# Source one-hots of the count strips on ScalarE, and SAGE's block product between the halves of a group's sums

**Profiler page.** How to read it: one execution, slowest core, us unless ns; L and a number is a source line. 1 busy time by engine, 2 the same in 40 slices (tenths; PEclk the granted TensorE clock), 3 DMA queues, 4 the chain that set the end, 5 groups by cost and what they waited for, 6 DMA issues and landing times. The chain is left out here.

```text
span 3129.8 us, 63626 instructions
## 1 busy us (share of the span) xinstructions
PE 2392.8 (76%) x17775; PEld 1893.2 (60%) x17775; DVE 1961.7 (63%) x5997; ACT 816.2 (26%) x1904; POOL 1682.8 (54%) x1779
## 2 busy tenths in 40 slices
PE   8788888887466556656667665677777699999998
PEld 6454444444455555545555554556666488888887
DVE  3688888886655555567888886788888421111222
ACT  3466676775000000001111111111111321111100
POOL 0677666661577777767777774777777300000000
PEclk9899999998677787778898887899989799999999
DMA  7898778772233333334444442443344222323332
GB/s 239 253 274 255 238 234 237 237 238 83 80 109 111 110 110 111 109 90 120 123 128 129 129 127 76 123 121 119 116 122 122 79 94 94 105 95 104 105 121 88
DMA packets 185889, 435.23 MB, mean 139 GB/s; under 512 B 43235, under 2 KB 89689, under 8 KB 185817
## 3 DMA queue, kind: packets, MB, share of 16 engines
q0 software_dynamic: 93184, 272.74, 29.7%
q1 hardware_dynamic: 89034, 158.35, 15.7%
q10 hardware_dynamic: 3600, 3.28, 0.3%
HBM read 390.51 MB, written 43.70 MB: 139 GB/s over the span
## 5 line engine op out<-in xcount | busy, mean ns | idle before, releaser
L834 POOL DMA_INDIRECT gath<-h_table,idx_slot x1248 | 1226.3, 983 | 371.4 <-issue 348.3
L1394 PE MATMUL banks<-onehot,gath 128*128 128x128 f32 x4992 | 799.6, 327 | 561.8 <-DMA gath<-h_table,idx_slot 531.9
L1394 PEld LDWEIGHTS banks<-onehot,gath 128*128 128x128 f32 x4992 | 741.9, 235 | 626.1 <-DMA gath<-h_table,idx_slot 472.7
L1597 PE MATMUL banks<-gath,misc 128*128 128x256 bf16 x1875 | 515.4, 275 | 0.0
L1597 PE MATMUL banks<-acc,misc 128*128 128x256 bf16 x2500 | 417.8, 276 | 8.6 <-DVE gath L2277 3.2
L2130 DVE TENSOR_SCALAR gath<-w_qkv 128x400 bf16<-128x400 f32 x800 | 281.5, 422 | 0.0
L1597 PEld LDWEIGHTS banks<-acc,misc 128*128 128x128 bf16 x2500 | 243.4, 98 | 49.0 <-DVE gath L2277 13.6
L832 POOL DMA_INDIRECT rh<-kv_table,idx_slot x208 | 216.9, 1043 | 99.0 <-issue 53.8
L832 POOL DMA_INDIRECT gath<-kv_table,idx_slot x208 | 213.4, 1026 | 95.1 <-issue 58.5
L1922 DVE TENSOR_SCALAR onehot<-iota_f,rel,ew_pad 128x128 f32<-128x128 f32 x832 | 225.0, 358 | 33.2 <-DVE x_rows L2105 19.0
L2013 DVE TENSOR_TENSOR acc<-acc,banks 128x256 f32 x156 | 64.7, 415 | 272.5 <-PE banks L1394 263.5
(11 more groups left out here) (239 smaller groups left out, 3400.2 us busy)
## 6 DMA issues: line engine op xcount, KB each, us to landing
misc<-counts SPq DMA_DIRECT2D x75, 800.0 KB, 4.3
counts<-misc SPq DMA_DIRECT2D x25, 800.0 KB, 3.8
gath<-h_table,idx_slot POOLq DMA_INDIRECT x1248
rh<-in_dst_rows SPq DMA_DIRECT2D x106, 128.0 KB
w_qkv<-in_ef_t SPq DMA_DIRECT2D x106, 128.0 KB
q_win<-q_table SPq DMA_DIRECT2D x210, 64.0 KB
rh<-mask_dram SPq DMA_DIRECT2D x424, 8.0 KB
kv_table<-onehot SPq DMA_DIRECT2D x25, 256.0 KB, 2.2
```

Source lines behind the costliest of these rows:

```text
L834: pool.indirect_dma_start(row_slot[:, k, t, :], None, source, row_index).then_inc(gath_done[k][t // HALF], 16)
L1394: last = nc.tensor.matmul(banks[:, 3 * k + c, 0:P], row_slot[:, k, t, c * P:(c + 1) * P], onehot[:, k, t, :], start=(t == 0), stop=(t == T ...
L1597: last = nc.tensor.matmul(banks[:, slot, 0:D], c_slot[:, slot, c, :], parts[n % 2][j][:, c, :], start=(c == 0 and j == 0), stop=(c == NB - ...
```

**Starting point.**

| what | value |
| --- | --- |
| time of the profiled execution | 3131.74 us |
| its span | 3129.8 us |
| PE busy | 2392.8 us (76%) |
| DVE busy | 1961.7 us (63%) |
| POOL busy | 1682.8 us (54%) |
| ACT busy | 816.2 us (26%) |
| source one-hots on DVE, into `gath`, L2127 | 131.0 us, 600 of 303 ns |
| key one-hots on DVE, L2130 | 281.5 us, 800 of 422 ns |
| strip copies on ACT, L1045 | 89.8 us, 200 of 500 ns |

**Computes.**

```python
x = _layernorm(x + _L0_gnn_ref(...))     # attention: softmax over the edges of a node
# L1, GCN: two hops, then a product
for _ in range(2):
    msg = segment_sum(norm[:, None] * h[src], dst); h = 0.5 * msg + 0.5 * x
x = _layernorm(x + relu(h) @ W.T + b)
# L2, SAGE: one hop, then a product
agg = segment_sum(feat[src] * eweight, dst)
x = _layernorm(x + concatenate([agg / deg, feat]) @ W.T + b)
# L3: three hops, each h = norm * segment_sum((h * norm)[src], dst)
x = _layernorm(x + relu(result))
```

**Change tried.** VectorE no longer makes the source one-hots. ScalarE makes them as relu(1 - |src - iota|): eight activations with Abs, a wait for them, and two with Relu in place, four tiles at a time. In its order they come first in the steps without a block, and behind the staging of the block in the others; the second strip's stand ahead of the square root. TensorE waits for `src_ready` ahead of a strip. Besides, TensorE's sums of the step's second group are cut into two halves of four tiles; in SAGE the block's product stands between them, in the other hops `turn_back`. In SAGE ScalarE turns the block ahead of a strip's copy, and VectorE normalizes the block ahead of adding the second group's sums. ScalarE's loop over the steps with strips ends one step later.

```diff
--- before.py
+++ after.py
@@ -1034,6 +1034,22 @@
                     nc.scalar.activation(h_rows[:, bass.ds(b, 1), :].rearrange("p a d -> p (a d)"), banks[:, B_TURN, UP], ACT.Copy,
                                          scale=scale(NORM, b)).then_inc(u_ready, 1)
 
+                def src_onehots(q, i, k):
+
+                    n = BUILDS.index(q) * NG
+                    calls = i * 2 + (n + k)
+                    tile0 = [act.value_load(tile0_i[0:1, bass.ds(calls * 2 + j, 1)], min_val=0, max_val=NT - ST) for j in range(2)]
+                    wait(act, strip_done, calls)
+                    for j in range(2):
+                        for t in range(ST):
+                            last = nc.scalar.activation(oh_src[k][j][:, t, :], iota_f[:, :], ACT.Abs, scale=-1.0,
+                                                        bias=src_lo[:, bass.ds(tile0[j] + t, 1)])
+                    last.then_inc(src_far, 1)
+                    act.wait_ge(src_far, calls + 1)
+                    for j in range(2):
+                        last = nc.scalar.activation(oh_src[k][j], oh_src[k][j], ACT.Relu, scale=-1.0, bias=ONE)
+                    last.then_inc(src_ready, 1)
+
                 def strip_copy(q, i, k):
 
                     n = BUILDS.index(q) * NG
@@ -1103,17 +1119,27 @@
                     def early(i):
                         if not isinstance(i, int) or i:
                             strip_copy(q, i - 1, 1)
+                        src_onehots(q, i, 0)
+                        src_onehots(q, i, 1)
                         strip_copy(q, i, 0)
 
                     def late(i):
                         b = i - LAG
                         static = isinstance(i, int)
+                        building = q in BUILDS and (not static or i < last_strips)
                         stage_block(q, b)
+                        if building:
+                            src_onehots(q, i, 0)
+                        if q == PASS_SAGE:
+                            turn_block(q, b)
                         if q in BUILDS and (not static or i <= last_strips):
                             strip_copy(q, i - 1, 1)
-                        turn_block(q, b)
+                        if q != PASS_SAGE:
+                            turn_block(q, b)
+                        if building:
+                            src_onehots(q, i, 1)
                         roots(q, b)
-                        if q in BUILDS and (not static or i < last_strips):
+                        if building:
                             strip_copy(q, i, 0)
                         finish_rows(q, b)
                         if q == PASS_SAGE and not (isinstance(b, int) and b == 0):
@@ -1124,7 +1150,7 @@
                         with act.Fori(1, LAG) as i:
                             early(i)
                     peeled = LAG + 1 if q == PASS_SAGE else LAG
-                    looped = last_strips - 1 if q in BUILDS else NG // 2
+                    looped = last_strips if q in BUILDS else NG // 2
                     for i in range(LAG, peeled):
                         late(i)
                     with act.Fori(peeled, looped) as i:
@@ -1382,11 +1408,16 @@
                     last.then_inc(win_done, 1)
 
                 def group_sums(q, g, k, i):
+                    half_sums(q, g, k, i, 0)
+                    half_sums(q, g, k, i, 1)
+
+                def half_sums(q, g, k, i, part_no):
                     h = pass_no(q)
-                    pe.wait_ge(oh_ready, g + (NG * h + 1))
-
-                    pe.wait_ge(evac_done, g + (NG * h + 1))
-                    for t in range(TG):
+                    if part_no == 0:
+                        pe.wait_ge(oh_ready, g + (NG * h + 1))
+
+                        pe.wait_ge(evac_done, g + (NG * h + 1))
+                    for t in range(part_no * HALF, (part_no + 1) * HALF):
                         half, t_half = t // (TG // 2), t % (TG // 2)
                         if t_half == 0:
                             gathered(pe, k, half, i, h)
@@ -1395,6 +1426,8 @@
                                                     start=(t == 0), stop=(t == TG - 1))
                         if t == TG // 2 - 1:
                             last.then_inc(half_read, 1)
+                    if part_no == 0:
+                        return
                     last.then_inc(grp_done, 1)
                     if q == PASS_GCN1:
 
@@ -1465,6 +1498,7 @@
 
                     n = BUILDS.index(q) * NG
                     pe.wait_ge(oh_strip, i * 2 + (n + k + 1))
+                    pe.wait_ge(src_ready, i * 2 + (n + k + 1))
 
                     pe.wait_ge(strip_out, i * 2 + (n + k + 1))
                     for j, bank in enumerate(STRIP_BANKS):
@@ -1543,9 +1577,13 @@
                         turn_rows(q, b)
                         if q in BUILDS and (not static or i <= last_strips):
                             strip(q, i - 1, 1)
-                        group_sums(q, i * 2 + 1, 1, i)
+                        half_sums(q, i * 2 + 1, 1, i, 0)
+                        if q == PASS_SAGE:
+                            product(q, b)
                         turn_back(q, b)
-                        product(q, b)
+                        half_sums(q, i * 2 + 1, 1, i, 1)
+                        if q != PASS_SAGE:
+                            product(q, b)
                         if q in BUILDS and (not static or i < last_strips):
                             strip(q, i, 0)
 
@@ -2122,9 +2160,6 @@
                         last = V.scalar_tensor_tensor(key_tile[:, k, j * ST:(j + 1) * ST], dstrip[:, bass.ds(tile0[j], ST)],
                                                       strip_no[:, bass.ds(s * 2 + j, 1)], key1[:, bass.ds(tile0[j], ST)], ALU.is_equal, ALU.mult)
                     last.then_inc(key_done, 1)
-                    for j in range(2):
-                        for t in range(ST):
-                            V.tensor_scalar(oh_src[k][j][:, t, :], iota_f[:, :], src_lo[:, bass.ds(tile0[j] + t, 1)], None, ALU.is_equal)
                     dve.wait_ge(key_done, s + 1)
                     for t in range(2 * ST):
                         last = V.tensor_scalar(oh_key[k][:, t, :], key_iota, key_tile[:, k, t:t + 1], None, ALU.is_equal)
@@ -2234,8 +2269,11 @@
                             prepare(q, i * 2 + 2, 0, i + 1)
                         if builds:
                             strip_onehots(q, i, 1)
+                        if q == PASS_SAGE:
+                            norm_step(q, b)
                         add_sums(q, i * 2 + 1, 1)
-                        norm_step(q, b)
+                        if q != PASS_SAGE:
+                            norm_step(q, b)
 
                     start = chain_total(chain)
                     size = LINKS[q]
```

**Estimate beforehand.** The prediction took GpSimd's gathers to set the pace while neighbour rows are gathered. It summed 10 us from faster gathers and 3 and 1 us at the ends of SAGE and GCN2 to 14 us less: 3122 us, range 3102 to 3140.

**Outcome.** Change in run time: -0.73%.

The changed kernel takes 3109.71 us (median of 6 runs, 3102.45 to 3111.94), the one before 3135.56 us in the same measurement (3123.34 to 3140.68). The ratio is 0.9927, with a 95% interval of 0.9908 to 0.9945: by the ratio some 23 us less, while the two medians lie 25.9 us apart. The profiled execution has a span of 3110.1 us, 19.7 us under the one before.

The account below looks back on a forecast made before the run.

Parts of the forecast that it names:

- That GpSimd's gathers set the pace, and VectorE slows them: In GCN2 and SAGE: GpSimd's gathers set the pace; VectorE's strip work lengthens each by 23 to 37 ns.
- The term of 10 us for the pace: Gathers of GCN2 and SAGE: taking source one-hots off VectorE gives back 40% of 25 us, 10 us.
- The ends, 3 and 1 us: Hop ends: SAGE's product between the sums' halves saves about 3 us; GCN2's earlier turn about 1 us.
- ScalarE's square root behind a strip of one-hots: Slower case: VectorE waits for the root, TensorE falls behind, gathers stall 1 us a double step: 3175 us; slower, chance 0.10.
- The 10 us of slack: Gathers in the hops: some 10 us of slack against the stall behind ScalarE's late square root.

Follow-up runs that it names:

- The two parts alone: Two runs against the kernel before: only ScalarE making the source one-hots, 3117.05 us; only the new order of TensorE's sums and VectorE's norm, 3121.67 us.

**Why the prediction was right, and where its sum was not.**

**The outcome.** The forecast was 3122 us, 14 us less, in a range of 3102 to 3140: 10 us from faster gathers in the second GCN hop (GCN2) and SAGE, 4 us from the ends of these hops. The kernel took 3109.71 us against 3135.56, by the ratio 0.73% less (0.55% to 0.92%). In the traces the gathers gave 18.1 us and the ends 4.7 us. The path and the direction were right and one term was 8 us too small; that the measured time lies in the range all the same is owed to the range's width.

The main cause: before, VectorE made the short source one-hots (128x128) of a strip directly ahead of its long key one-hots (128x400). Some gathers of GpSimd then waited for a whole run of eight key one-hots: six in the trace before (2.1 to 3.5 us instead of 0.95), none after. These six are 12.9 of the 18.1 us by which the two stretches of gathers shrank. With the source one-hots kept on VectorE and only moved behind the key one-hots, the long gathers vanished as well, and the kernel took 0.55% less (3115.19 us against 3131.79); made twice ahead of them, there were 34 long gathers, and the kernel took 3.0% more.

**That GpSimd's gathers set the pace, and VectorE slows them: right.** The pauses between gathers stayed the issue's own before and after. ScalarE, which now makes the one-hots, doesn't touch them: after the change a gather mostly beside its one-hots with VectorE idle takes 946 ns (27 gathers), and one with both idle 952 ns (57). With VectorE made to do the source one-hots again in their old place, for nobody, five long gathers came back in the trace, and 12.7 of the 18.1 us.

**The term of 10 us for the pace: mis-sized, and for a wrong reason.** It took the source one-hots' share of VectorE's strip work, 40%, of the 25 us by which gathers were longer than in a hop without strips, and one gather of 1.05 us beside them for typical. The share is itself too large: it adds up the 0.28 us that one source one-hot lasts, but eight overlap and end after some 1.7 us, so that they fill about 3.2 of 9.6 us of strip work in a step of the loop. That matters little. The stretches of gathers in GCN2 and SAGE shrank by 18.1 us. Over all gathers before, those mostly beside source one-hots took 0.97 us, those beside key one-hots 1.04 (without the long ones), and those with VectorE idle 0.95. So the ordinary slowing comes mostly from the key one-hots, which stayed: gathers beside them still take 1.03 us after the change, and all ordinary ones together gave back just 3.1 us of their time above 0.95 us. What the sum lacked was the six long gathers. They showed in the maximum of the gathers' durations, 3496 ns beside a median of 949. Of the windows whose means the sum used, GCN2's (307 gathers, 996 ns) holds three of them, which make 18 of its 37 ns over the first hop's 959; SAGE's (982 ns) holds none of SAGE's two.

**How the long gathers come about.** Three traced kernels have VectorE's source one-hots once, right ahead of the key one-hots: the one before, the one with only the new order of TensorE and VectorE, and the changed one with source one-hots made again on VectorE for nobody. They hold 6, 8 and 5 long gathers. All 19 start between 0.60 us ahead of a run of key one-hots and 0.85 us into it, and all end either 0.12 to 0.13 or 0.81 to 0.83 us behind that run. They wait until VectorE is through with it.

It isn't that gathers now start at other moments: between 105 and 116 gathers start in that same stretch of a run in each of these three traces, and between 108 and 112 in each of the four traces without a long one. Neither the amount of VectorE's work nor the length of the unbroken run decides: with the same work in another place, or in the same run the other way round, there was no long gather. What goes with it in every trace is what stands directly ahead. In the kernels with long gathers each of the 100 runs of key one-hots follows the short one-hots without a pause. In the four without them each follows a wait of VectorE for its own key tile, 35 ns idle, which the short one-hots had hidden. Whether that small pause or the kind of instruction ahead is what counts wasn't separated, and why only 5 to 8 of some 110 gathers wait isn't known.

The Trainium skill, page "SBUF — State Buffer", section "SBUF: two separate sides", says that GpSimd can't write the descriptors of its DMAs while VectorE runs an instruction in a two-port mode, as it is then locked out of the ports that the two engines share. The trace agrees in so far as the long gathers end behind VectorE's run. No run here shows whether these one-hots run in such a mode, and the page doesn't say why the same run of 2.79 us costs most gathers beside it only 0.08 us, or why short one-hots ahead make some wait for all eight instructions.

**The ends, 3 and 1 us: right in sum.** SAGE's end fell from 29.7 to 26.2 us, because the last sums are staged 0.4 us after they are added instead of 3.6. GCN2's fell from 29.5 to 28.3 us. The 1 us there is what was left of two larger effects, as the next point shows.

**ScalarE's square root behind a strip of one-hots: it happens, but only at an end.** This was the way named by which the kernel could become slower. With the one-hots on ScalarE but TensorE's and VectorE's order as before, the root waited 2.0 us for a strip of one-hots at GCN2's end, and that end grew to 32.4 us. The forecast put nothing there. The new order puts `turn_back`, and so the one-hots behind it, ahead of the last gathers' sums, and takes 4.1 us off that end. Inside the hops no stall followed: GpSimd waited for TensorE for 2.4 us in a window of 400 us of GCN2 and 3.4 us in one of 330 us of SAGE. The 10 us of slack that the forecast named stand in no row and weren't measured.

**What stays open.** From GCN2's first gather to the last hops, the trace of the kernel with the source one-hots behind the key one-hots is 16.9 us shorter than that of the kernel before, and its timed median 16.6 us; for the source one-hots behind the adding of the sums it is 13.3 and 13.7 us. For two kernels that have long gathers the traces show less than the timed runs. With only the new order of TensorE and VectorE the timed runs took 3121.67 us against 3134.43, 0.54% less (0.33% to 0.75%), though the one trace is just 3.9 us shorter in that stretch and has eight long gathers; with the source one-hots made again on VectorE for nobody the medians lie 15.6 us apart and the trace shows 10.2. The traced execution of the first was the slowest of its runs; whether the others had fewer long gathers isn't known. The two parts alone sum to 1.2%, both together give 0.73%. Each trace is a single execution, so a count of six or eight long gathers is that of one run, and how much of the timed 23 us the long gathers are is shown for the traced runs alone.

**What to carry to other kernels.**

Where gathers issued by GpSimd set the pace, read the maximum of their durations beside the median, not only the mean, and look at what VectorE does during the longest. Then try the order of VectorE's work first: here moving the 16 source one-hots of a step behind the key one-hots on the same engine made the kernel 0.55% faster, where moving them to ScalarE together with the new order of the sums made it 0.73% faster. Work that goes to an idle engine must also be followed to the tails of a stage, where its place in that engine's order decides what waits.

**What the runs showed of the hardware.**

- Short VectorE one-hots (128x128, 0.2 us apart) directly ahead of long ones (128x400, 0.35 us apart) go with GpSimd gathers that take 2 to 3.5 us instead of 0.95, to just behind the end of the long ones; short ones behind the long ones don't. There are 19 such gathers in three traces, and none in four others, in which VectorE pauses for 35 ns ahead of the long ones.
- Eight more short ones in front raised the count in one trace from 6 to 34, and the kernel's time by 93 us, with VectorE still not busy all the time (174 to 177 of 200 us).
- ScalarE's 128x128 activations to bf16 (388 ns each) and in-place ones of 128x512 (716 ns) cost a gather nothing: 946 ns mostly beside them, 952 ns with both engines idle.
